# Reordered start-up of a two-layer transformer kernel: weights loaded in thirds behind x, output-bias product after the first row's projections

## The edit

SyncE now issues the load of x's row 0 first, then the weights in three loads (q, k and v columns), each with a semaphore. ScalarE's queue has the identity, the q/k bias and the turn table first, under a semaphore of their own, and the four other constants after them; TensorE starts when the first three are there. The splits into high and low parts go by thirds: high parts at the start of step -1, the low parts of q and k there too, and the low part of v, with the two constants in bfloat16, in unit 1 of VectorE's step -1. Layer norm of row 0 (step -2) now stands ahead of all splits. In step -1 TensorE runs a unit's q/k projection ahead of its side job (before: behind it). The output-bias product, its addition, its spreading and its two copies move from the preamble to unit 6 of step -1, in another PSUM tile (`turned_p`); TensorE then waits for the copies before it goes on to unit 7.

```diff
         @block.sync
-            sp.dma_start(wqkv_sb[:, :], w_qkv).then_inc(wqkv_loaded, 16)
+            def load_weights(part):
+                of = slice(part * FEATS, (part + 1) * FEATS)
+                sp.dma_start(wqkv_sb[:, of], w_qkv[:, of]).then_inc(w_loaded[part], 16)
...
                     if u == 0 and (b + 2).exists():
                         load_x(b + 2)
+                    if u == 0 and b.static and b.number() == -2:
+                        for part in range(3):
+                            load_weights(part)
...
         @block.scalar
-            for dst, src in ((ident[:, :], identity), (bqk_sb[:, :], bias_qk), (mask_f[:, :], masks), (bv_sb[:, :], bias_v),
-                             (bout_sb[:, :], bias_out), (wout_sb[:, :, :], w_out), (turn_sb[:, :, :, :], turns)):
+            for dst, src in ((ident[:, :], identity), (bqk_sb[:, :], bias_qk), (turn_sb[:, :, :, :], turns)):
+                act.dma_start(dst, src).then_inc(first_loaded, 16)
+            for dst, src in ((mask_f[:, :], masks), (bv_sb[:, :], bias_v), (bout_sb[:, :], bias_out), (wout_sb[:, :, :], w_out)):
                 act.dma_start(dst, src).then_inc(const_loaded, 16)
...
-            act.wait_ge(wqkv_loaded, 16)
-            act.activation(w_hl[:, HI, :], wqkv_sb[:, :], ACT.Copy).then_inc(w_hi, 1)
-            act.wait_ge(bias_ready, 1)
-            for t in range(TILES):
-                act.activation(ball_sb[:, t, :], side_p[:, 0:D], ACT.Copy).then_inc(const_act, 1)
+            def split_high(part):
+                of = slice(part * FEATS, (part + 1) * FEATS)
+                act.wait_ge(w_loaded[part], 16)
+                act.activation(w_hl[:, HI, of], wqkv_sb[:, of], ACT.Copy).then_inc(w_hi, 1)
+            def copy_bias():
+                act.wait_ge(bias_ready, 1)
+                for t in range(TILES):
+                    act.activation(ball_sb[:, t, :], turned_p[:, 512:512 + D], ACT.Copy).then_inc(const_act, 1)
...
+                if b.static and b.number() == -1:
+                    for part in range(3):
+                        split_high(part)
...
+                    if u == 6 and b.static and b.number() == -1:
+                        copy_bias()
...
         @block.vector
-            dve.wait_ge(const_loaded, 16 * 7)
...
-            dve.tensor_tensor(w_hl[:, LO, :], wqkv_sb[:, :], w_hl[:, HI, :].bitcast(F32), ALU.subtract).then_inc(w_lo, 1)
+            def split_low(part):
+                of = slice(part * FEATS, (part + 1) * FEATS)
+                dve.wait_ge(w_hi, part + 1)
+                dve.tensor_tensor(w_hl[:, LO, of], wqkv_sb[:, of], w_hl[:, HI, of].bitcast(F32), ALU.subtract).then_inc(w_lo, 1)
+            def make_constants():
+                dve.wait_ge(const_loaded, 16 * 4)
+                dve.tensor_copy(ident_h[:, :], ident[:, :])
+                dve.tensor_copy(mask_sb[:, :], mask_f[:, :]).then_inc(const_made, 1)
+            def add_out_bias():
+                dve.wait_ge(bv_product, 1)
+                dve.tensor_tensor(bsum_sb[:, :], turned_p[0:1, 0:D], bout_sb[:, :], ALU.add).then_inc(bsum_made, 1)
...
+                if b.static and b.number() == -1:
+                    dve.wait_ge(first_loaded, 16 * 3)
+                    for part in range(2):
+                        split_low(part)
+                if b.static and b.number() == 0:
+                    dve.wait_ge(const_act, 2)
...
+                    if u == 1 and b.static and b.number() == -1:
+                        split_low(2)
+                        make_constants()
...
+                    if u == 6 and b.static and b.number() == -1:
+                        add_out_bias()
...
         @block.tensor
-            pe.wait_ge(const_loaded, 16 * 7)
-            for p in range(PAIRS):
-                last = pe.matmul(qk_p[0:1, 0:D], bv_sb[:, p:p + 1], wout_sb[:, p, :], start=p == 0, stop=p == PAIRS - 1)
...
-            pe.wait_ge(const_act, 2)
-            pe.wait_ge(w_lo, 1)
+            pe.wait_ge(first_loaded, 16 * 3)
+            def sum_bias():
+                pe.wait_ge(const_loaded, 16 * 4)
+                for p in range(PAIRS):
+                    last = pe.matmul(turned_p[0:1, 0:D], bv_sb[:, p:p + 1], wout_sb[:, p, :], start=p == 0, stop=p == PAIRS - 1)
+                last.then_inc(bv_product, 1)
+                pe.wait_ge(bsum_made, 1)
+                pe.matmul(turned_p[:, 512:512 + D], ones_row[:, :], bsum_sb[:, :], start=True, stop=True).then_inc(bias_ready, 1)
...
+                    first = b.static and b.number() == -1
+                    if first:
+                        if u < 2:
+                            pe.wait_ge(w_lo, u + 1)
+                        project_qk(nxt, u)
+                        if u == 0:
+                            pe.wait_ge(w_lo, 3)
                     job = SIDE_JOB[u]
...
-                    if nxt.exists():
+                    if nxt.exists() and not first:
                         project_qk(nxt, u)
-            pe.wait_ge(const_made, 1)
+                    if u == 6 and b.static and b.number() == -1:
+                        sum_bias()
+                        pe.wait_ge(const_made, 1)
+                        pe.wait_ge(const_act, 2)
```

More of the change, by code:

```diff
@@ L155, in attention_part @@
         side_p = ps("side_p", [128, 512])
-        wqkv_loaded = sem("wqkv_loaded")
+        w_loaded = [sem(f"w_loaded{i}") for i in range(3)]
+        first_loaded = sem("first_loaded")
         const_loaded = sem("const_loaded")
@@ L160, in attention_part @@
         const_act = sem("const_act")
+        eps_made = sem("eps_made")
         w_hi = sem("w_hi")
@@ L350, in exponentials @@
                 last.then_inc(exp_done, 1)
-            act.wait_ge(const_made, 1)
+            act.wait_ge(eps_made, 1)
             def step(b):
                 nxt, prev, new = b + 1, b + -1, b + 2
+                if b.static and b.number() == -1:
+                    for part in range(3):
+                        split_high(part)
                 for u in range(PAIRS):
@@ L381, in _ @@
         def _(dve):
-            dve.wait_ge(const_loaded, 16 * 7)
+            dve.memset(eps_col[:, :], EPS).then_inc(eps_made, 1)
             dve.memset(ones_row[:, :], 1.0)
[L384 to L390, removed]
-            dve.tensor_tensor(w_hl[:, LO, :], wqkv_sb[:, :], w_hl[:, HI, :].bitcast(F32), ALU.subtract).then_inc(w_lo, 1)
+            def split_low(part):
[9 more added lines that the diff above has]
+                dve.tensor_tensor(bsum_sb[:, :], turned_p[0:1, 0:D], bout_sb[:, :], ALU.add).then_inc(bsum_made, 1)
             def normalise(row):
@@ L479, in finish_end @@
                                   ALU.add).then_inc(out_step, 1)
-            dve.wait_ge(const_act, 2)
             def step(b):
                 nxt, prev, new = b + 1, b + -1, b + 2
+                if b.static and b.number() == -1:
[4 more added lines that the diff above has]
+                    dve.wait_ge(const_act, 2)
                 for u in range(PAIRS):
@@ L513, in _ @@
         def _(pe):
-            pe.wait_ge(const_loaded, 16 * 7)
-            for p in range(PAIRS):
-                last = pe.matmul(qk_p[0:1, 0:D], bv_sb[:, p:p + 1], wout_sb[:, p, :], start=p == 0, stop=p == PAIRS - 1)
-            last.then_inc(bv_product, 1)
-            pe.wait_ge(bsum_made, 1)
-            pe.matmul(side_p[:, 0:D], ones_row[:, :], bsum_sb[:, :], start=True, stop=True).then_inc(bias_ready, 1)
-            pe.wait_ge(const_act, 2)
-            pe.wait_ge(w_lo, 1)
+            pe.wait_ge(first_loaded, 16 * 3)
[6 more added lines that the diff above has]
+                pe.matmul(turned_p[:, 512:512 + D], ones_row[:, :], bsum_sb[:, :], start=True, stop=True).then_inc(bias_ready, 1)
             TERMS = ((HI, HI), (LO, HI), (HI, LO))
```

## What the kernel has to compute

```python
x = x + layernorm(attention(layernorm(x)))     # first layer: 16 heads of 64, within a row
x = x + layernorm(block(layernorm(x)))         # second layer: attention over rows, experts

def attention(x):
    proj = x @ W_in.T + b_in                   # W_in: 3072 x 128 (q, k, v: 1024 features each)
    q, k, v = split_heads(proj)
    q, k = rope(q, sin, cos), rope(k, sin, cos)
    att = softmax(where(causal, q @ k.T / sqrt(64), -inf))
    return (att @ v) @ W_out.T + b_out
```

## The kernel as it stood

| what | value |
|---|---|
| time, median of 3 runs | 1904.48 us (1904.14 to 1905.34) |
| profiled execution, its own time | 1904.5 us |
| span of its trace | 1902.7 us |
| TensorE matmul busy | 1761.4 us, 93% |
| VectorE busy | 1423.8 us, 75% |
| ScalarE busy | 1071.3 us, 56% |
| GpSimd busy | 943.0 us, 50% |
| first of 40 slices: TensorE busy, granted clock | 5 tenths, 8 tenths |
| first of 40 slices: moved by DMA | 163 GB/s |

### Its profile

One profiled execution on the slowest core, in us unless ns is written; L12 is line 12 of the kernel. 1 busy time (PEld: TensorE's weight loads), 2 busy tenths in 40 slices (PEclk: granted clock), 3 DMA queues, 4 the chain that ended last, 5 costly groups with the idle time before them and its releaser, 6 DMA issues. The chain is left out here.

```text
span 1902.7 us, 50901 instructions
## 1 busy us (share of the span) xinstructions
PE 1761.4 (93%) x17106; PEld 1461.3 (77%) x17106; DVE 1423.8 (75%) x3758; ACT 1071.3 (56%) x3089; POOL 943.0 (50%) x1255
## 2 busy tenths in 40 slices
PE   5999999999999999999999996499999999999997
PEld 3777777777777777777777774388888888888886
DVE  4777677677777777777777774579888788888885
ACT  2666666666666666566666664346554554545552
POOL 1656666666666666666666663134433333334322
PEclk8999999999999999999999999699999999999999
DMA  4223222222222223223223221000000010000000
GB/s 163 75 68 76 73 65 74 70 66 76 68 68 76 66 69 77 65 68 77 66 67 77 67 68 33 23 2 19 18 18 19 24 30 19 18 19 18 18 13 23
DMA packets 104380, 99.78 MB, mean 52 GB/s; under 512 B 20673, under 2 KB 70722, under 8 KB 103874
## 3 DMA queue, kind: packets, MB, share of 16 engines
q1 hardware_dynamic: 103392, 96.79, 19.8%
q10 hardware_dynamic: 866, 1.26, 0.2%
HBM read 22.47 MB, written 8.39 MB: 16 GB/s over the span
## 5 line engine op out<-in xcount | busy, mean ns | idle before, releaser
L428 DVE SCALAR_TENSOR_TENSOR turned_ab<-qk_p,bqk_sb,turn_sb 128x512 f32<-128x512 f32 x512 | 360.3, 745 | 283.3 <-PE qk_p L534 283.1
L286 POOL TENSOR_TENSOR qk<-turned_ab,swapped_b 128x512 f32<-128x512 f32 x256 | 325.9, 1273 | 409.5 <-DMA swapped_b<-turned_ab 324.8
L340 ACT ACTIVATE probs_T<-turned_p 128x768 f32<-128x768 f32 x256 | 208.1, 813 | 406.8 <-PE turned_p L589 406.8
L348 ACT ACTIVATE probs<-scores,neg_max 128x256 f32<-128x256 f32 (+1 forms) x1024 | 415.6, 426 | 6.6 <-DVE neg_max L437 6.6
L437 DVE TENSOR_REDUCE neg_max<-scores 128x2 f32<-128x512 f32 (+1 forms) x512 | 257.4, 544 | 5.2 <-PE scores L578 0.5
L1131 PEld LDWEIGHTS down<-w_sb,mid 128*128 128x128 f32 x2048 | 247.2, 192 | 11.8 <-ACT mid L895 1.6
L589 PE MATMUL turned_p<-ident,probs 128*128 128x128 f32 x1536 | 217.0, 277 | 41.9 <-DVE heads_T L451 32.8
L1131 PE MATMUL down<-w_sb,mid 128*128 128x128 f32 x2048 | 249.3, 275 | 1.2 <-DVE acc L977 1.2
L895 ACT ACTIVATE mid<-up 128x512 f32<-128x512 f32 x256 | 149.7, 607 | 167.4 <-PE up L1122 162.2
L534 PE MATMUL qk_p<-x_hl,w_hl 128*128 128x256 f32 x1536 | 236.2, 289 | 5.1 <-DVE turned_ab L428 5.1
L296 POOL TENSOR_SCALAR probs<-probs,inv 128x256 f32<-128x256 f32 x512 | 240.7, 484 | 0.0
(11 more groups left out here) (118 smaller groups left out, 2730.3 us busy)
## 6 DMA issues: line engine op xcount, KB each, us to landing
swapped_b<-turned_ab SPq DMA_DIRECT2D x1024, 64.0 KB, 2.0
x_in<-in_x SPq DMA_DIRECT2D x32, 128.0 KB, 2.2
x_res<-in_x SPq DMA_DIRECT2D x32, 128.0 KB, 2.4
x<-x_new SPq DMA_DIRECT2D x32, 128.0 KB, 1.9
xb<-x SPq DMA_DIRECT2D x16, 256.0 KB, 3.2
xr<-x SPq DMA_DIRECT2D x16, 256.0 KB, 3.1
out<-fin SPq DMA_DIRECT2D x64, 64.0 KB, 1.8
w_sb<-in_w SPq DMA_DIRECT2D x2, 1024.0 KB, 8.0
```

The source lines that it names most:

```text
L286: pool.tensor_tensor(qk[row.parity][:, side, 2 * j:2 * j + 2, :], turned_ab[n % 4][:, 0, :, :], swapped_b[n % 4][:, :, :], ALU.add).then_i ...
L340: act.activation(probs_T[u % 2][:, :], turned_p[:, 0:2 * KEYS], ACT.Copy).then_inc(probsT_copied, 1)
L348: last = act.activation(probs[u % 4][:, h, at:at + keys], scores[u % 2][:, h, at:at + keys], ACT.Exp, bias=neg_max[u % 4][:, t, h:h + 1], ...
L428: last = dve.scalar_tensor_tensor(out=turned_ab[n % 4][:, :, c, :], in0=part, scalar=bqk_sb[:, col:col + 1], in1=turn_sb[:, side, :, :], o ...
```

## A guess before measuring

Engines were taken as nearly full behind the first 60 us, so only the start-up's chain counted: 9.7 us gained less 3.9 for the bias work, 5.8 us net, giving 1898.6 us, between 1894.5 and 1903.5.

## Measured

Run time stayed within half a per cent, down by 0.38%.

The changed kernel takes 1898.22 us (median of 11 runs, 1895.67 to 1905.14) against 1905.78 us (median of 11 runs of the kernel before, taken over more sessions than the three in the table). The ratio is 0.9962, with a 95% interval of 0.9951 to 0.9973; on 1905.78 us that is 7.2 us less (5.1 to 9.3). One of the 11 runs of before took 5869.87 us and does not enter the ratio.

A forecast was written before the change was run, and what follows sets the result against it.

The forecast's parts named there:

- the start-up's chain: Operations from row 0's layer norm to the second turn, followed one after another; forecast to end 9.7 us earlier.
- the moved bias work: Between the seventh projection and the first scores' mask: product 3.57 us plus about 2, 5.6 us, of which 1.7 hidden.
- The second turn: In row 0's start-up, at 28.71 us before; forecast near 19 us, 9.7 us earlier.
- the turn table landing: At the head, third on its queue; estimated at 8 us from the weights' arrival at 7.88, against 12.12 before.
- 1.7 us hidden behind GpSimd: Part of the 5.6 us bias work taken as free, since TensorE already waits that long for GpSimd at 51.44 us.
- The strongest counter-case: Turn table still at 12 us (4 lost), bias costing 5.6, a turn held up 2 us: nothing gained, about 1906.5 us.
- swaps held up behind the second layer's loads: Part of the counter-case: swaps issued while the second layer's weights still load hold up a turn by 2 us.

## Afterwards

### Why the prediction was right

The time was forecast 5.8 us lower; it is 7.2 us lower (5.1 to 9.3). The mechanism was right: the start-up's chain became shorter by nearly what was forecast, and the moved bias work took part of it back. That the absolute time is met within 0.4 us (1898.22 against 1898.6) is luck in part: at the end of row 0, the first row of the first layer, the gain is 9.1 us, more than forecast, because the bias work was sized too dear and TensorE's clock was left out, and the second layer's scatter is as large as the gain.

- **The main cause is the head.** Layer norm's statistics of row 0 now start at 3.37 us, when x has landed ahead of the weights, instead of behind the whole split of the weights at 19.20. The second turn (VectorE's second product with the table of sines and cosines, the forecast's mark) was forecast near 19 us, 9.7 earlier; it came at 19.36, 9.35 earlier, with the turn table landing at 8.67 where 8 was put. With the loads put back in their old order row 0's end came 3.2 us later, with the splits put ahead of the layer norm 3.3 later, with the bias work put back ahead of the first projection 3.7 later, out of the 9.1 that row 0's end gained. So no part carries the gain alone, and the bias work moved alone, in the kernel before, gave 1.6. These are marks of one profiled execution each, which can be off by 1.6; by the ratios to before, the times of the three kernels (1899.91 to 1900.64 us) say 2.7 to 3.8 us each, with intervals that overlap the changed kernel's.
- **The bias work at its new place was sized too dear.** Forecast were 5.6 us between the seventh projection and the mask of the first scores, from the product's 3.57 us at the head and about 2 for the rest. It takes 3.38: the product 1.91 and the rest 1.47. The 3.57 belonged to a TensorE that had just begun to work. The profile shows no granted clock below 1.00 there (its first record lies later), but the durations tell: the first projection's six matmuls take 1.65 us after idle time and 0.98 with 6.1 us of matmuls added ahead of the transposes. With the bias work put back ahead of the first projection the product took 3.57 us again, and moved alone, in the kernel before, into a stretch at the lower clock, it took 3.28.
- **1.7 us hidden behind GpSimd: the size is borne out, the reason only in part.** The forecast took TensorE's wait of 1.74 us for GpSimd at the first transposed probabilities as room that the bias work would fill. That wait is still 1.64 us in the changed kernel, so it was not filled. What hides the bias work is that a longer wait would stand there without it: with the bias work spread into TensorE's gaps the mask came 4.75 us earlier but the transposed probabilities only 3.05, the rest going into a wait of 3.06 us.
- **Left out: TensorE's clock.** Between 30 and 60 us the granted clock was 0.77 before and is 1.00 after. From the mask, where 6.1 us of gain were left, to row 0's last addition, where it was 9.1, the kernel gained 3 us more. Three groups of matmuls account for 2.0 of them: the first scores take 0.92 instead of 1.65 us, and behind the first transposed probabilities a value product takes 0.95 instead of 1.63 and a projection 0.87 instead of 1.48.
- **The second layer scatters.** In the nine profiled executions, one of each kernel, whose TensorE program had no added instructions, it took 584 to 592 us from the first to the last final addition, with a changing sum of stalls (21.5 us in the kernel before, 24.4 in the changed one) and of stretches at the lower clock. That is as much as the whole gain, so one profile's span (2.7 us shorter) misleads, and marks inside the trace tell more. Stalls of this kind, not the start-up, were the larger reserve: 16 tiny matmuls at the start of the kernel before took 13.8 us off it.
- **The strongest counter-case did not occur.** It had the turn table landing at 12 us still; it landed at 8.67. It also had swaps held up behind the second layer's loads, and that did happen, though it held up no turn: GpSimd's first addition started 5.6 us behind the first swap's issue (15.24), where a swap takes 2.0 us in the median, but the fifth turn, the first that needs it, came at 28.15, when its projection was done.

```profile
20.86 1.27 POOL L294 TENSOR_TENSOR qk<-turned_ab,swapped_b 128x512 f32<-128x512 f32 x1 [20.42 <-DMA swapped_b<-turned_ab]
```

### What to carry to other kernels

In a start-up, follow what each first operation truly waits for and issue its loads first; then look at which work can stand in gaps of the same engine, and price moved TensorE work by rows at the clock of its new place. Read a change of a few microseconds at a mark right behind the place of the change, not only at the span. When an engine idles in the middle of its own run of small instructions and nothing ends the wait, look for transfers of the instruction queue in that run and try a few idle instructions ahead of it: where the program's instructions stand can be worth more than the change (13.8 us here against 7.2).

### What the runs showed that was not expected

Adding 8 or 16 TensorE matmuls that compute nothing used, at the head of the program, brought the second layer, some 1200 us later, to 571 to 575 us from 584 to 592, in the kernel before as in the changed one. The stalls sat ahead of the last 1 to 6 of 128 small matmuls, 1.2 to 2 us in 11 or 12 of the 16 chunks, 14.7 us in all before and 17.3 in the changed kernel; without them the run goes through in 1.30 us.

The changed kernel's page lists the instruction queue's transfers (packets, MB, share of 16 engines):

```profile
q8 instruction: 90, 1.47, 0.3%
```

That is 16.3 KB a packet. The Trainium skill, "Runtime: NRT & Kernel Launch", section "Instruction fetch mechanics", says that instructions are fetched in blocks of 16 KiB, 256 instructions, and that this is mostly hidden. The packets' size agrees, and so does "mostly": behind 1300 us the kernel before has 63 such packets, and 15 of them are followed by a stall of over 1 us that nothing else ends. In the run of small matmuls it is not hidden. All 104 stalls in that run, in the nine kernels without added instructions, have a packet of this queue that begins 0.4 to 1.4 us ahead of the stall, and the stall ends 1.2 to 1.6 us after the packet has landed. In the five kernels with added matmuls the only packet in such a run lies in the first chunk, and no stall is left. That TensorE waits there for its own instructions fits all of this, and fits a run of 128 matmuls and 128 weight loads; the profile does not say what a packet holds, so it remains an inference, while it is shown that moving the stream takes packets and stalls out of the run. A second stall, 1.3 to 2.9 us at the first matmuls of every second chunk, stayed with the added matmuls too; nothing was tried against it.
